# Neighbourhood attention with masks folded into the maximum, and 25 position taps dealt out anew over three engines

**Profiler page.** One profiled execution on the slowest core, in us unless ns is written; L12 is line 12 of the kernel. 1 busy time (PEld: TensorE's weight loads), 2 busy tenths in 40 slices (PEclk: granted clock), 3 DMA queues, 4 the chain that ended last, 5 costly groups with the idle time before them and its releaser, 6 DMA issues. The chain is left out here.

```text
span 1394.0 us, 48110 instructions; the slowest of 8 cores (1364.0 to 1394.0 us)
## 1 busy us (share of the span) xinstructions
PE 1221.0 (88%) x20642; PEld 880.9 (63%) x20644; DVE 1078.0 (77%) x1580; ACT 812.9 (58%) x1952; POOL 800.8 (57%) x597
## 2 busy tenths in 40 slices
PE   6999899999777787988888898988898989999886
PEld 3366655544335777777786787878787878743433
DVE  8488766553664787878897899999999999927574
ACT  0577644445344555656574675776776776444574
POOL 5032244300213777878796898998999999900000
PEclk9999999989887898999999999999999999999987
DMA  7075000000116776566656665655555555110000
GB/s 191 9 194 124 2 1 1 1 1 0 35 25 102 142 137 125 103 108 123 126 107 129 121 140 121 144 137 125 142 133 140 133 138 139 29 35 0 1 1 18
DMA packets 75748, 121.54 MB, mean 87 GB/s; under 512 B 54076, under 2 KB 60844, under 8 KB 75104
## 3 DMA queue, kind: packets, MB, share of 16 engines
q1 hardware_dynamic: 75536, 118.46, 39.3%
HBM read 104.19 MB, written 13.45 MB: 84 GB/s over the span
## 5 line engine op out<-in xcount | busy, mean ns | idle before, releaser
L1322 DVE TENSOR_TENSOR_SCAN H<-A,PS 128x454 f32<-128x454 f32 x672 | 680.2, 1079 | 81.2 <-PE PS L1089 79.6
L1260 POOL TENSOR_TENSOR H<-H,CR 128x896 f32<-128x896 f32 x336 | 646.5, 1938 | 113.4 <-DVE H L1322 107.3
L1089 PE MATMUL PS<-DGB,DUT 56*64 56x112 f32 x10752 | 609.1, 264 | 68.1 <-issue 47.7
L1100 PE MATMUL PS<-H,WP 64*64 64x224 f32 x5376 | 602.4, 365 | 37.3 <-issue 37.0
L1089 PEld LDWEIGHTS PS<-DGB,DUT 56*64 56x64 f32 x10752 | 548.7, 136 | 134.2 <-issue 118.2
L1201 ACT ACTIVATE A<-DL,Aneg 128x448 f32<-128x448 f32 x672 | 386.2, 656 | 29.3 <-DVE H L1322 27.4
L1100 PEld LDWEIGHTS PS<-H,WP 64*64 64x64 f32 x5376 | 327.2, 134 | 47.4 <-issue 43.5
L1209 ACT ACTIVATE A<-H 128x4 f32<-128x4 f32 x168 | 34.2, 204 | 146.9 <-DVE H L1322 146.3
L679 DVE SCALAR_TENSOR_TENSOR LED<-Vp,WP,LED 96x448 f32<-96x448 f32 x91 | 65.9, 724 | 1.5
L574 PE MATMUL PS<-Vp,DG 96*96 96x448 f32 x154 | 66.7, 558 | 0.0
L1198 ACT ACTIVATE A<-hc 128x12 f32<-128x12 f32 x48 | 10.8, 225 | 91.3 <-DVE H L1322 63.3
(11 more groups left out here) (281 smaller groups left out, 1667.7 us busy)
## 6 DMA issues: line engine op xcount, KB each, us to landing
CR<-c_rows SPq DMA_DIRECT2D x112, 448.0 KB, 5.4
DGB<-b_diagonals SPq DMA_DIRECT2D x112, 392.0 KB
b_diagonals<-zeros SPq DMA_DIRECT2D x7, 1568.0 KB
M<-in_masks_dram SPq DMA_DIRECT2D x1, 1715.0 KB, 17.7
WP<-in_packed_dram SPq DMA_DIRECT2D x1, 1562.0 KB, 17.6
XPF<-in_x_dram SPq DMA_DIRECT2D x1, 1176.0 KB, 10.7
xg_save<-XG SPq DMA_DIRECT2D x1, 1176.0 KB, 5.6
XG_again<-xg_save SPq DMA_DIRECT2D x1, 1176.0 KB, 7.4
```

The lines of the kernel that those rows point to most:

```text
L1089: ins = pe.matmul(b_pair(n, pair, side(h))[:, :, FIRST + TB * i:FIRST + TB * i + TB], DUT[r, KS * (z % 2) + k, at_t, :], DG[r, n // GROUP ...
L1100: ins = pe.matmul(PS[side(1 - h), Y_BANK[k], HT * half:HT * half + HT], w("ident", 64 * h, 64 * h + 64)[side(h), :], H[side(h), m % GROUP, ...
L1260: pool.tensor_tensor(h, h, CR[:, g % N_ROWS, :, HT * half:HT * half + HT], ALU.mult).then_inc(c_up, 1)
L1322: dve.tensor_tensor_scan(h[:, s], a[:, s], flat[:, base(n, pair):base(n, pair) + 2 * SEG], 0.0, ALU.mult, ALU.add).then_inc(scanned, 1)
```

**Starting point.**

| | us |
|---|---|
| median of 3 executions | 1386.53 |
| lowest, highest | 1378.62, 1407.9 |
| profiled execution | 1395.74 |
| its span, slowest core (core 2) | 1394.0 |
| PE busy | 1221.0 (88%) |
| DVE busy | 1078.0 (77%) |
| ACT busy | 812.9 (58%) |
| POOL busy | 800.8 (57%) |

**Reference program.**

```python
# layer 0 (fp32), one image of 96 x 56 x 56; HEADS = 3, hd = 32
x = x + _dw(x, pos_w, pos_b, 1)
y = _ln(x, n1_w, n1_b)
qkv = _conv1x1(y, qkv_w, qkv_b)
lepe = _dw(qkv[:, 2 * c:], lepe_w, lepe_b, 2)      # 5 x 5 depthwise: 25 position taps
...
v = _na(q, k, v, 7, 1)        # each query attends to the 7 x 7 keys around it
v = _na(q, k, v, 9, 6)        # then to 9 x 9 keys, 6 apart
res = res + lepe
x = x + _conv1x1(res, op_w, op_b)
x = x + fc2(gelu(fc1(_ln(x))))

def _na(q, k, v, kern, dil):
    ...
    attn = jnp.einsum('bnhwc,bnhxwyc->bnhwxy', q, kn)
    a = jax.nn.softmax(attn.reshape(*attn.shape[:4], -1), axis=-1).reshape(attn.shape)
    return jnp.einsum('bnhwxy,bnhxwyc->bnhwc', a, vn)
# layer 1: 1x1 convolutions, a 3x3 depthwise one and a selective scan in four directions
# layers 2, 3: attention without softmax and a feed-forward net in quantised floats
```

**Patch.** The mask products on TensorE are gone. One VectorE instruction (`tensor_tensor_reduce`) reads the scores from PSUM and the mask from SBUF, adds them with the sign turned, stores the result in SBUF (`Pr`) and reduces it to the negated maximum; ScalarE's exponential reads it from there, in place, with scale -1. The score banks are free once VectorE has read them. Of the 25 taps GpSimd now takes 5 (a product, and from the second tap on a sum in a second instruction, in buffers of the front that are idle then), VectorE 10, TensorE 10. In the first attention GpSimd runs 22 of its 35 units and VectorE 14 of its 70; the others run in the second. A unit is one tap for 8 rows (96 x 448). ScalarE does its exponentials ahead of its copies in both attentions now. In the front, GpSimd clears only the borders of four padded images.

```diff
--- before.py
+++ after.py
@@ -35,9 +35,11 @@
 DT_ROWS = 2 * NS + DR + 1
 
 POS_PE = (5, 6, 7, 8)
-LEPE_FIRST, LEPE_SECOND = 7, 7
-LEPE_ROUNDS = 25 - LEPE_FIRST - LEPE_SECOND
-LEPE_PE = LEPE_FIRST + LEPE_SECOND
+LEPE_POOL, LEPE_DVE = 5, 10
+LEPE_PE = LEPE_POOL + LEPE_DVE
+LEPE_ROUNDS = 25 - LEPE_PE
+POOL_FIRST, DVE_FIRST = 22, 14
+MOST = 3.0e38
 DWA_PE = tuple(range(4, 9))
 
 TILE_OF = (0, 0, 1)
...
@@ -289,8 +291,15 @@
                     for tap in POS_PE:
                         pool.tensor_scalar(posD[:, tap, :], w("ident", 0, 96)[0:96, :], w("pos_w", tap, tap + 1), None,
                                            ALU.mult).then_inc(ready, 1)
-                    for t in (Q, Kp, Vp, V1):
-                        pool.memset(t[:, :], 0.0).then_inc(ready, 1)
+                    for t in (Q, V1):
+                        t3 = t[:, :].rearrange("c (h w) -> c h w", w=QW)
+                        pool.memset(t3[:, HW:QW, :], 0.0)
+                        pool.memset(t3[:, 0:HW, HW:QW], 0.0).then_inc(ready, 1)
+                    for t3 in (Kp3, Vp3):
+                        pool.memset(t3[:, 0:PAD, :], 0.0)
+                        pool.memset(t3[:, PAD + HW:PW, :], 0.0)
+                        pool.memset(t3[:, PAD:PAD + HW, 0:PAD], 0.0)
+                        pool.memset(t3[:, PAD:PAD + HW, PAD + HW:PW], 0.0).then_inc(ready, 1)
 
                 @block.tensor
                 def _(pe):
...
@@ -379,7 +389,7 @@
             if n > 0:
                 eng.wait_ge(s, n)
 
-        def attention(which, Q, Kp, Vp, V1, RES, mask, LED, DG):
+        def attention(which, Q, Kp, Vp, V1, RES, mask, LED, DG, PLED, WV):
 
 
             NI, NJ = (7, 4) if which == 1 else (6, 6)
...
@@ -443,7 +453,18 @@
 
                     return range(total * n // span, total * (n + 1) // span) if n < span else range(0)
 
-                taps, first_tap, ahead = (LEPE_FIRST, 0, 0) if which == 1 else (LEPE_SECOND, LEPE_FIRST, 8)
+                pool_units = range(0, POOL_FIRST) if which == 1 else range(POOL_FIRST, NCH * LEPE_POOL)
+                dve_units = range(0, DVE_FIRST) if which == 1 else range(DVE_FIRST, NCH * LEPE_DVE)
+
+                def pool_due(n):
+
+                    lo, span = (3, 25) if which == 1 else (0, 20)
+                    return [pool_units[i] for i in due(len(pool_units), n - lo, span)] if n >= lo else []
+
+                def dve_due(n):
+
+                    lo, span = (10, 14) if which == 1 else (0, 28)
+                    return [dve_units[i] for i in due(len(dve_units), n - lo, span)] if n >= lo else []
 
                 TILES_A_ROW = 5
 
...
@@ -495,6 +516,22 @@
                         pool.tensor_copy(RB[:, n % 2, :].rearrange("q (h a) -> q h a", h=HEADS),
                                          rinv[:, n % 2, :].rearrange("q (h a) -> q h a", a=1).broadcast_to([NQ, HEADS, HD]))\
                             .then_inc(spread, 1)
+
+                    def weigh(u):
+
+                        i, t = divmod(u, LEPE_POOL)
+                        o = row_block(PLED, i)
+                        scale = w("lepe_w", t, t + 1).rearrange("c (h w) -> c h w", h=1).broadcast_to([C, 8, HW])
+                        done = u - pool_units[0]
+                        if t == 0:
+                            pool.tensor_tensor(o, tapped_rows(i, t), scale, ALU.mult).then_inc(pooled, 1)
+                            return
+                        at_least(pool, pooled, done)
+                        products = sum(x % LEPE_POOL > 0 for x in pool_units[:done + 1])
+                        v = WV[:, 0:CH].rearrange("c (h w) -> c h w", w=HW)
+                        pool.tensor_tensor(v, tapped_rows(i, t), scale, ALU.mult).then_inc(weighted, 1)
+                        pool.wait_ge(weighted, products)
+                        pool.tensor_tensor(o, o, v, ALU.add).then_inc(pooled, 1)
 
                     place(0)
                     gather(0)
...
@@ -511,18 +548,16 @@
                                                .broadcast_to([C, LEPE_ROUNDS, C]),
                                                w("lepe_w", LEPE_PE, 25).rearrange("c (t k) -> c t k", k=1)
                                                .broadcast_to([C, LEPE_ROUNDS, C]), ALU.mult).then_inc(diagonals, 1)
+                        for u in pool_due(n):
+                            weigh(u)
 
                 @block.tensor
                 def _(pe):
-                    pe.wait_ge(masks_in[which], 16)
-
                     def scores(n):
                         pe.wait_ge(placed, n + 1)
                         for h in range(HEADS):
-                            at_least(pe, exped, 3 * (n - 1) + h + 1)
-                            pe.matmul(score(n, h), identb[0:NQ, 0:NQ], mask[:, n * NK:(n + 1) * NK], start=True, stop=False)
-                        for h in range(HEADS):
-                            pe.matmul(score(n, h), QC[n % 3][head(h), :], window(Kp3, Kp, 1, n)[head(h)], start=False,
+                            at_least(pe, maxed, 3 * (n - 1) + h + 1)
+                            pe.matmul(score(n, h), QC[n % 3][head(h), :], window(Kp3, Kp, 1, n)[head(h)], start=True,
                                       stop=True).then_inc(scored, 1)
 
                     def turn(n):
...
@@ -596,12 +631,11 @@
 
                     def exponentials(n):
 
-                        at_least(act, p_turned, n - 1)
                         at_least(act, inverted, n - 2)
                         for h in range(HEADS):
                             act.wait_ge(maxed, HEADS * n + h + 1)
-                            nc.scalar.activation(Pr[n % 2][:, h, :], score(n, h), ACT.Exp, bias=nmx[:, n % 3, h:h + 1],
-                                                 accum_out=rsum[:, n % 3, h:h + 1]).then_inc(exped, 1)
+                            nc.scalar.activation(Pr[n % 2][:, h, :], Pr[n % 2][:, h, :], ACT.Exp, scale=-1.0,
+                                                 bias=nmx[:, n % 3, h:h + 1], accum_out=rsum[:, n % 3, h:h + 1]).then_inc(exped, 1)
 
                     def keep(n):
                         act.wait_ge(p_turned, n + 1)
...
@@ -623,23 +657,22 @@
                         nc.scalar.activation(RT[n % 2][:, :], turned_r(), ACT.Copy).then_inc(r_kept, 1)
 
                     for n in range(T + 2):
-                        if which == 2 and 1 <= n <= T:
-                            keep(n - 1)
-                        if which == 2 and n >= 2:
-                            keep_r(n - 2)
                         if n < T:
                             exponentials(n)
-                        if which == 1 and 1 <= n <= T:
+                        if 1 <= n <= T:
                             keep(n - 1)
-                        if which == 1 and n >= 2:
+                        if n >= 2:
                             keep_r(n - 2)
 
                 @block.vector
                 def _(dve):
                     def maximum(n, h):
-                        at_least(dve, exped, 3 * (n - 3) + h + 1)
+                        if h == 0:
+                            at_least(dve, p_turned, n - 1)
                         dve.wait_ge(scored, 3 * n + h + 1)
-                        dve.tensor_reduce(nmx[:, n % 3, h:h + 1], score(n, h), AXX, ALU.max, negate=True).then_inc(maxed, 1)
+                        dve.tensor_tensor_reduce(out=Pr[n % 2][:, h, :], in0=score(n, h), in1=mask[:, n * NK:(n + 1) * NK],
+                                                 scale=-1.0, scalar=MOST, op0=ALU.add, op1=ALU.min,
+                                                 accum_out=nmx[:, n % 3, h:h + 1]).then_inc(maxed, 1)
 
                     def keep_values(n):
                         dve.wait_ge(v_turned, n + 1)
...
@@ -667,25 +700,25 @@
 
                     def tap(u):
 
-                        i, t = divmod(u, taps)
+                        i, t = divmod(u, LEPE_DVE)
                         o = row_block(LED, i)
-                        v, at_tap = tapped_rows(i, first_tap + t), first_tap + t
-                        scale = w("lepe_w", at_tap, at_tap + 1)
-                        if at_tap == 0:
-                            ins = dve.tensor_scalar(o, v, scale, None, ALU.mult)
+                        at_tap = LEPE_POOL + t
+                        if t == 0:
+                            at_least(dve, pooled, LEPE_POOL * (i + 1) - pool_units[0])
                         else:
-                            if t:
-                                dve.wait_ge(tapped, u)
-                            ins = dve.scalar_tensor_tensor(out=o, in0=v, scalar=scale, in1=o, op0=ALU.mult, op1=ALU.add)
-                        ins.then_inc(tapped, 1)
+                            at_least(dve, tapped, u - dve_units[0])
+                        dve.scalar_tensor_tensor(out=o, in0=tapped_rows(i, at_tap), scalar=w("lepe_w", at_tap, at_tap + 1),
+                                                 in1=o if t else row_block(PLED, i), op0=ALU.mult, op1=ALU.add)\
```

(17 more changed lines are left out.)

**Forecast.** TensorE was taken to bound the second attention: 13 us off it, 9 of them expected to show as VectorE nears its limit, less 2 lost in the first attention, 7 us faster. Predicted 1379 us, range 1367 to 1392.

**After the run.** Change in run time: +3.6%.

| | before | after |
|---|---|---|
| median, us | 1386.59 | 1435.05 |
| lowest, highest, us | 1378.62, 1407.9 | 1430.62, 1436.66 |
| profiled execution, us | 1395.74 | 1430.62 |
| its span, slowest core, us | 1394.0 | 1428.8 |

After takes 1.0359 times the time of before, 95% interval 1.0296 to 1.0421: slower by about 48 us (1435.05 less 1386.59).

What follows compares the result with a forecast made beforehand.

Steps and rivals of the forecast that it cites:

- TensorE is the limit of the second attention: Second attention: TensorE busy all 30 us read; masks about 8 and one of eleven rounds about 5, 13 us off.
- VectorE's tile takes 3.0 to 3.2 us: Second attention: VectorE comes close to limiting, against 3.4 us a tile now and about 3.05 on TensorE; 9 of 13 us expected.
- The other terms: VectorE's tile, second attention: three maxima at 0.3 us with sum and store; about 0.7 for reciprocal, read-out and join.
- The first attention loses up to 0.1 us a tile: First attention: 3.41 us tile, ScalarE waiting for VectorE stays; longer maximum adds 1 to 3 us over 28 tiles, 2 counted.
- GpSimd just fits: First attention: product and sum about 1.14 us each, with 1.0 us of copies, make 3.3 us a tile on GpSimd.
- TensorE's clock stays as it is: Second attention: TensorE was read at full clock before; the prediction named no change of clock and gave it no size.
- The strongest way to the other side: Both attentions: VectorE and GpSimd slow each other, units 3 us or more, both become limits; about 1402 us; slower 0.03.

**Why the prediction was wrong.**

The forecast was 7 us faster, 1379 us; the kernel got 48 us slower, 1435.05 us. The main cause: on 2 to 7 of the 8 cores TensorE's clock fell from 2.4 to 1.2 GHz (in the profile about 40 us into the second attention) and stayed there up to the feed-forward part, so that this attention took 169.8 to 171.5 us instead of the 119.1 to 120.7 us of the cores that kept the clock. It fell right behind a gap of 0.99 us on TensorE, which two slow tiles of VectorE open. VectorE is slow there because its taps run beside GpSimd's product and sum and lose against them: a memset on GpSimd that makes its product start about 0.1 us later removed slow taps, gap and fall, and the kernel took 0.9986 of before (0.993 to 1.0043) instead of 1.0359.

- *TensorE is the limit of the second attention, and the change takes about 13 us from it, 8 by the masks and 5 by one of the eleven rounds of diagonal products.* Right as to the limit, too large in size. With GpSimd's taps left out there, TensorE was busy without a break and the attention took 114.1 to 116.2 us against 124.3 to 126.1 before, 10 us less; with the masks folded into the maximum, ScalarE's exponentials ahead of its copies and the taps as before it took 119.0 to 119.2 us, which puts the masks at 5 to 7 us.
- *VectorE's tile takes 3.0 to 3.2 us, with two taps at 0.72 us, so 9 us of the 13 remain.* This step failed. A tap was priced from the kernel before, in which GpSimd made no product or sum beside it. Beside both a tap took 1.44 us, and several of the tiles concerned took 3.61 us on core 3 (from one tile's first exponential to the next's), where the tiles behind GpSimd's last tap settled at 3.08 us. The other terms were fair: maximum with sum and store 0.25 us plus 0.08 us for the read-out, against an estimate of 0.3. On the cores with full clock the gain was 5 us, not 9.
- *The first attention loses up to 0.1 us a tile, 2 us in all, and GpSimd just fits.* The tile was right: 3.51 us against 3.41. The loss was not: the whole of it took 102.7 to 108.1 us against 104.4 to 107.6, as before had a few longer tiles among those of 3.41 us. GpSimd's product took 0.93 us there, less than the 1.14 us assumed, and its sum 1.42 us (median, core 3), more than that.
- *TensorE's clock stays as it is.* The prediction didn't say this, but its sum needs it, and this is the step that turned the sign. The strongest way to the other side was that VectorE and GpSimd slow each other until both stages are limited by them: the mechanism was named, but priced at about 1402 us, without the clock, and slower by over 2% got 3 chances in 100. The clock was full before (1.00 from 230 to 260 us), where TensorE never paused for over 0.2 us between 185 and 240 us. With VectorE as the limit of some tiles it does pause, and the profile of before can't vouch for its clock. That missing term is 50 us.

On the four cores that kept their clock in the profile, the whole kernel took 5.8 us less than the mean of before, which is close to the 7 us forecast. That is luck rather than merit: the second attention gave 5 us and not 9, and the first lost nothing.

The slow taps are a matter of which engine starts far enough ahead. After the change VectorE's tap was recorded 23 to 38 ns ahead of GpSimd's product, and the product won (0.93 us, taps 1.44 us). With the masks put back and the taps dealt out anew it was 54 to 62 ns ahead, and the tap won (0.67 us, the next tap mostly 1.24 us, product 1.41 us); then no clock fell, at 0.9948 of before (0.9889 to 1.0007). Delaying VectorE there with one reciprocal brought slow taps, gaps and fallen clocks back: 1454.85 us against 1412.87 before on the same chip. The Trainium skill, SBUF — State Buffer, section Who interferes with whom, says that a VectorE instruction with two SBUF inputs contends with a GpSimd instruction that reads SBUF, and "Issue order, not op shape, decides who blocks." The traces agree: the same two instructions, and either one is the slow one. The start that the profile records is not quite that order, as a tap recorded up to 38 ns ahead still lost.

More work on TensorE was no cure: with 108 dead products in this attention 5 of 8 cores still fell, behind a gap of 0.84 to 0.86 us. Nor was less work the cause: with GpSimd's taps left out and the same work on TensorE there was no gap, and no core fell.

What stays open: that the clock falls because of the gap, and not of something else that comes with the slow taps, rests on the timing alone, as no run had one without the other. It can't be the whole account either: in the first attention of the kernel after, TensorE is busy for only 52.10 of 65.00 us (core 3), with pauses of 0.71 us in nearly every tile, and the clock stays full on all eight cores. On the other cores the same gap of 0.98 to 0.99 us had no effect, and why one core falls and the next doesn't is not settled. What would bring the clock back within the attention wasn't tried either. At the start of this attention, in the kernel after, it stood at 0.50 from 170.4 to 173.6 us on core 3, while eight warm-up products (128x512) ran on TensorE, and at 1.00 from 173.8 us; no run put such products further in.

**What to carry to other kernels.**

Before work is moved to GpSimd beside VectorE instructions that read two SBUF operands, price both engines' instructions at the time that they take beside each other, here 1.44 us for a tap of 0.67 us, and look at which of the two is released first; a small instruction that makes the engine off the critical path start later can decide it. And when a change takes the limit away from TensorE, ask what its clock will do in the new gaps: look at the granted clock of every core by stage, since the slowest of eight sets the time and the busy share reads 100% at half clock too. The second attention at half clock cost 50 us here, ten times what the change gained in it.

**What the runs showed of the hardware.**

- TensorE's clock fell behind single gaps of 0.84 to 0.99 us, with TensorE busy for 8.4 to 9.0 of the last 10 us before the fall: on 12 cores in three profiles (4 after the change, 5 with dead products, 3 with VectorE delayed), each 1.3 to 2.3 us after the start of that gap; 12 other cores had such a gap (0.83 to 0.99 us) and held. In the four changed kernels without a gap of over 0.2 us between 185 and 240 us (without GpSimd's taps, with the fused maximum alone, with the taps alone, with GpSimd delayed) none of the 32 profiled cores stayed at half clock. In the first attention after the change, pauses of 0.71 to 0.87 us and a busy time of 52.10 of 65.00 us left the clock at 1.00, so neither the length of a pause nor the busy time alone tells the fall.
- Once down it stayed down for 136.5 us (after the change) and 143.4 us (the other two kernels), with TensorE busy for all of nearly every window (30.00 of 30.00 us), and came back in the feed-forward part. The Trainium skill, TensorE: Matmul & The Clock Gate, section What's actually happening, says that the clock follows how busy TensorE has been recently and that activity releases it. The fall fits this; the stay at 0.50 through a stretch that the profile calls fully busy doesn't, and here the measurement decides, with the reserve that the profile models where products end.
- A tap of VectorE and a product of GpSimd (96 x 448 fp32) that start within 0.1 us of each other slow one of the two: the tap from 0.67 to 1.44 us or the product from 0.93 to 1.41 us. One small instruction, which moved the two starts against each other by 0.07 to 0.12 us, changed which one it was, and with it the time of the kernel from 1.0359 to 0.9986 of before in one direction and from 0.9948 of before to 1454.85 us (before 1412.87) in the other.
